# Gate and up layers of a gated feed-forward: three f16 products in place of one fp32 product

## The chip, the cores and the metric

The kernel runs on one core of one Trainium2 chip. The metric is device time in microseconds (us), the median of the runs. A profiled execution of the same kernel gives the trace from which all durations here are taken. Engines are named as the profile names them: PE is TensorE (PEld its weight loads), DVE is VectorE, ACT is ScalarE, POOL is GpSimd, SP is SyncE, whose queue issues most DMAs.

## The reference, cut to what matters

The program is a chain of four blocks over 2048 tokens of width 128, all in fp32: an attention with 16 heads of 64, a feed-forward with ternary weights, an attention with 16 heads of 8 and a Gaussian term, and a linear layer with a low-rank addition. Each block is followed by a residual and a layer norm. The change touches the feed-forward, the second block:

```
def _tlin(x, w, s):
    return jnp.einsum('bsi,oi->bso', x, w) * s
h = jax.nn.silu(_tlin(x, w1_w, w1_s)) * _tlin(x, w2_w, w2_s)
h = jax.nn.gelu(_tlin(h, h1_w, h1_s), approximate=False)
h = jax.nn.gelu(_tlin(h, h2_w, h2_s), approximate=False)
return _tlin(h, w3_w, w3_s)
```

Here w1 (gate) and w2 (up) are 512 x 128, h1 and h2 are 512 x 512, w3 is 128 x 512, and x are the normalised features of the first block. The weights are -8, 0 or 8 in the inputs used.

## The kernel before, in words

The program has three stages, one after the other: the first attention (0 to 826 us of the span), the feed-forward with the projections of the second attention (826 to about 1030 us), and the second attention with the last layer. All order is written out by hand, engine by engine, with semaphores; there is no scheduler at run time.

**First attention.** PE works in 320 turns of scores, row maxima and probabilities times values. At the end of a turn at most one extra operation is placed on PSUM bank ps_y, from a list that a planner fills by due times: projections of the next head pair (`qk`, `v`), sums and outputs (`sum`, `yo`), maxima (`mt`), and the transposes of the feed-forward's weights (`wt`). A `wt` operation is four PE transposes into ps_y (L464), then one ACT copy to the fp32 tile wt (L392), which frees ps_y through semaphore s_yf. For w1 and w2 there is one such operation each, due in the second head pair. The `qk` operations of later head pairs are already made of three f16 products each (L422): weights and features are each split in a high part and the low rest, and the products high x high, high x low and low x high are accumulated in one PSUM bank.

**Feed-forward.** The tokens go through in four chunks of 512 (c = 0 to 3). Per chunk: `to_tokens` (four transposes, L980), `norm` on DVE (statistics, a root on ACT, four scalings, L1202 to L1217), `to_features` (four transposes into ps_t, L986), `features_out` on ACT (copy from ps_t to xt, L1105). Then `gate_up` for o = 0 to 3: one fp32 matmul 128x512 for the gate (L995, bank ps_g) and one for up (L1000, bank ps_u), each bank in two copies. `silu` on ACT (L1112) and `gated` on DVE (L1228) empty them; a gate matmul waits for the silu two steps before, an up matmul for the gated product two steps before. Then `hidden` twice (16 matmuls each per chunk, L1013), `last_layer` (4 matmuls, L1022) and `residual` on DVE. An fp32 matmul stands in the trace as two matmul records.

While chunk c is in its hidden layers, PE also does the second norm of chunk c-1 (`n1`), its projections q, k, v, f for the second attention (`project`), and the first norm of chunk c+1 (`n0`), so that xt of chunk c+1 is ready before its gate layer. DVE does `query`, `key` and `value` for these projections, in this order, ahead of `residual`. In chunk 0 nothing is ahead: the chain norm, to_features, features_out, gate runs in the open. Behind `norm("n0", 0)` DVE has a list of small constants to write (L1264 to L1277), which stand ahead of the first `gated`; two of them feed, by way of SP, the constant rows of the second attention.

The lines of gate_up that the change replaces:

```
pe.matmul(ps_g[n % 2][:, :], wt["w1"][:, 0, o * P:(o + 1) * P], xt[:, CHUNK[c]], start=True, stop=True)
pe.matmul(ps_u[m % 2][:, :], wt["w2"][:, 0, o * P:(o + 1) * P], xt[:, CHUNK[c]], start=True, stop=True)
```

Of the kernel before, what the change touches and what calls it, by code (L numbers as in the profile page):

```python
# [10 lines left out]
ALU = mybir.AluOpType  # L11
# [19 lines left out]
def build(nc, a, out):  # L31
# [7 lines left out]
    NH = HID // P  # L39
    LAYERS = (("w1", NH, 1), ("w2", NH, 1), ("h1", NH, NH), ("h2", NH, NH), ("w3", 1, NH))  # L40
    mid = ExitStack()
    wt = {n: mid.enter_context(nc.sbuf_tensor(f"wt_{n}", [P, i, o * P], F32)) for n, o, i in LAYERS}
    sc = {n: mid.enter_context(nc.sbuf_tensor(f"sc_{n}", [P, o], F32)) for n, o, i in LAYERS}


# [1 line left out]
    with ExitStack() as ctx:  # L47
# [55 lines left out]
        s_xt = sem("s_xt")  # L103
        s_xtc = [sem(f"s_xtc{g}") for g in range(4)]
        s_wst = sem("s_wst")
        s_hx = sem("s_hx")
        s_hw = sem("s_hw")
        s_xs = sem("s_xs")
# [223 lines left out]
        @block.scalar  # L332
        def _(act):
            for n, dst in (("k", wk), ("q", wq), ("v", wv)):
                act.dma_start(dst[:, 0:2, :], a[f"L0_attn_{n.upper()}_w"].rearrange("h m d -> m h d")[:, 0:2, :])\
                    .then_inc(s_ld0[n], 16)
            for g in (1, 3):
                act.wait_ge(s_xt, g + 1)
                act.activation(xt[:, g * QC:(g + 1) * QC], x_bank(g), ACT.Copy).then_inc(s_xtc[g], 1)

            act.wait_ge(s_ld0["k"], 32)
            act.wait_ge(s_ld0["q"], 32)
            for i in range(8):
                n, c = "kq"[i % 2], i // 2
                act.wait_ge(s_pj, i + 1)
                act.activation(hi[n][:, 0, c * QC:(c + 1) * QC], ps_e[:, i % 4 // 2, i % 2], ACT.Identity,
                               bias=(bk if n == "k" else bq)[:, 0:1]).then_inc(s_pjh, 1)
            for g in range(4):
                act.wait_ge(s_pj, 9 + g)
                act.activation(v[:, 0, 4 * g:4 * g + 4, :].rearrange("p t d -> p (t d)"), ps_e[:, g // 2, g % 2], ACT.Copy)\  # L350
                    .then_inc(s_pjv, 1)

            def exps(turn):
                u, kt = TURNS[turn]
                o = off(u % NQ, kt)
                act.wait_ge(s_st, turn + 1)
                if MASKED[turn]:
                    act.wait_ge(s_mk, MASKED[turn])
                if turn >= RING:
                    act.wait_ge(s_pv, turn - RING + 1)  # L360
                    act.wait_ge(s_ad, ADDED[turn - RING])
                act.activation(probs[:, turn % RING, :, o:], ps_e[:, turn % 2, :, o:], ACT.Exp, scale=1.0 / math.sqrt(D0))\  # L362
                    .then_inc(s_ex, 1)

            def copy_pv(u):
                act.wait_ge(s_pv, FIRST[u + 1])
                if u >= 2:
                    act.wait_ge(s_cx, u - 1)
                act.activation(pv_raw[:, u % 2], ps_o[:, :], ACT.Copy).then_inc(s_oc, 1)  # L369

            def empty(op):
                kind, i, n = op
                if kind == "qk":
                    (p, i), c = divmod(i, 8), i % 8 // 2
                    name = "kq"[i % 2]
                    act.wait_ge(s_yp, n + 1)
                    if p >= 2:
                        act.wait_ge(s_st, TP * (p - 1))
                    act.activation(hi[name][:, p % 2, c * QC:(c + 1) * QC], ps_y[:, :], ACT.Identity,
                                   bias=(bk if name == "k" else bq)[:, p:p + 1]).then_inc(s_hi, 1)  # L380
                elif kind == "v":
                    p, g = divmod(i, 4)
                    act.wait_ge(s_yp, n + 1)
                    if p >= 2:
                        act.wait_ge(s_pv, TP * (p - 1))
                    act.activation(v[:, p % 2, 4 * g:4 * g + 4, :].rearrange("p t d -> p (t d)"), ps_y[:, :], ACT.Copy)\
                        .then_inc(s_yf, 1)
                elif kind == "wt":
                    name, o = FGROUPS[i]
                    out = wt[name][:, 0, :] if o is None else wt[name][:, :, o * P:(o + 1) * P]  # L390
                    act.wait_ge(s_yp, n + 1)
                    act.activation(out, ps_y[:, :] if o is None else ps_y[:, :].rearrange("p (i q) -> p i q", q=P), ACT.Copy)\  # L392
                        .then_inc(s_yf, 1)

            for turn, (u, kt) in enumerate(TURNS):
                exps(turn)
                if turn == 8:
                    act.wait_ge(s_ws, 2)
                    act.dma_start(raw["h1"][:, :, :], a["L0_ffn_h1_w"].rearrange("(t p) i -> p t i", p=P)).then_inc(s_ldf, 16)
                if kt == 1 and u > 0:  # L400
                    copy_pv(u - 1)
                for op in PLAN[turn][1]:
                    empty(op)
            copy_pv(NU - 1)
# [193 lines left out]
        def _(dve):  # L598
# [38 lines left out]
            def empty(op):  # L637
# [9 lines left out]
                elif kind == "qk":  # L647
                    (p, i), c = divmod(i, 8), i % 8 // 2
                    name = "kq"[i % 2]
                    cols = slice(c * QC, (c + 1) * QC)  # L650
                    dve.wait_ge(s_hi, 8 * (p - 1) + i + 1)
                    dve.scalar_tensor_tensor(lo[name][:, p % 2, cols], ps_y[:, :], (bk if name == "k" else bq)[:, p:p + 1],
                                             hi[name][:, p % 2, cols], ALU.add, ALU.subtract).then_inc(s_yf, 1)
                elif kind == "sum":
                    dve.wait_ge(s_yp, n + 1)
                    if i >= 1:
                        dve.wait_ge(s_rb[(i - 1) % 2], 64 * ((i - 1) // 2 + 1))
                    dve.reciprocal(rden[:, :], ps_y[:, 0:P]).then_inc(s_yf, 1)
                elif kind == "yo":
                    cols = slice(i % NQ * QC, (i % NQ + 1) * QC)  # L660
                    dve.wait_ge(s_yp, n + 1)
                    if i >= NQ:
                        dve.wait_ge(s_yf, AT["yo", i - NQ] + 1)
                    else:
                        dve.wait_ge(s_yi, 1)
                    dve.tensor_tensor(yt[:, cols], yt[:, cols], ps_y[:, :], ALU.add).then_inc(s_yf, 1)
# [110 lines left out]
    with ExitStack() as ctx:  # L777
# [17 lines left out]
        rstd = sb("rstd", [P, 4])  # L795
        t1 = sb("t1", [P, 4])
        xn = sb("xn", [P, 4, P])

        w1 = {n: sb(f"l1_{n}", [P, DM]) for n in ("wq", "wk", "wv", "wfq", "wfg")}
        col = {n: sb(f"l1_{n}", [P, 1]) for n in ("bq", "bk", "bfq", "bfg", "up", "uz")}  # L800
# [36 lines left out]
        s_fb = sem("s_fb")  # L837
        s_tp = sem("s_tp")
        s_tf = sem("s_tf")
        s_ve = sem("s_ve")  # L840
        s_rt = sem("s_rt")
        s_g = sem("s_g")
# [129 lines left out]
        def _(pe):  # L972
# [10 lines left out]
            def to_features(norm, c):  # L983
# [2 lines left out]
                    tr = pe.transpose(ps_t[:, t * P:(t + 1) * P], xn[:, t, :] if norm == "n0" else x1t[:, 4 * c + t, :], ident[:, :])  # L986
                tr.then_inc(s_tp, 1)

            def gate_up(c, o):
                n = NH * c + o  # L990
                if o == 0:
                    pe.wait_ge(s_tf, T_AT["n0", c] + 2)
                if n >= 2:
                    pe.wait_ge(s_ga, n - 1)
                pe.matmul(ps_g[n % 2][:, :], wt["w1"][:, 0, o * P:(o + 1) * P], xt[:, CHUNK[c]], start=True, stop=True)\  # L995
                    .then_inc(s_g, 1)
                m = U_W[c, o]
                if m >= 2:
                    pe.wait_ge(s_gu, m - 1)
                pe.matmul(ps_u[m % 2][:, :], wt["w2"][:, 0, o * P:(o + 1) * P], xt[:, CHUNK[c]], start=True, stop=True)\  # L1000
                    .then_inc(s_u, 1)

            def hidden(c, k, o):
                n = 2 * NH * c + NH * k + o
# [93 lines left out]
        def _(act):  # L1098
# [3 lines left out]

            def features_out(norm, c):
                act.wait_ge(s_tp, T_AT[norm, c] + 2)
                act.activation(xt[:, CHUNK[c]], ps_t[:, :], ACT.Copy).then_inc(s_tf, 1)  # L1105

            def silu(c, o):
# [81 lines left out]
        def _(dve):  # L1189
# [8 lines left out]
            def norm(name, c):  # L1198
# [20 lines left out]
                                            ALU.subtract, ALU.mult)  # L1219
                ins.then_inc(s_tf, 1)  # L1220

            def gated(c, o):
                n, m = NH * c + o, U_W[c, o]
                dve.wait_ge(s_u, m + 1)
                dve.wait_ge(s_ga, n + 1)
                if c > 0 and o == 0:
                    dve.wait_ge(s_h, 2 * NH * (c - 1) + NH)
                dve.scalar_tensor_tensor(act_a[:, o, :], ps_u[m % 2][:, :], sc["w2"][:, o:o + 1], gate[:, n % 2, :],  # L1228
                                         ALU.mult, ALU.mult).then_inc(s_gu, 1)
# [31 lines left out]
                ins.then_inc(s_jf, 1)  # L1261

            norm("n0", 0)
            dve.memset(v1[:, :, :, D1:D1 + 1], 1.0)  # L1264
            dve.memset(crow[0:1, 3, :], 1.0).then_inc(s_cr, 1)
            dve.memset(crow[0:1, 4, :], -1.0).then_inc(s_cr, 1)
# [12 lines left out]
            for c in range(NQ):  # L1279
# [6 lines left out]
                if c > 0:  # L1286
                    query(c - 1)
                    key(c - 1)
                    value(c - 1)
                residual(c)  # L1290
            c = NQ - 1
# [562 lines left out]
```

## Time and profile before

| what | us |
|---|---|
| median of 3 runs | 1805.87 |
| lowest and highest run | 1804.33, 1807.78 |
| profiled execution, device time | 1805.38 |
| its span (first to last instruction) | 1803.7 |
| PE busy | 1594.1 |
| DVE busy | 1257.7 |
| ACT busy | 961.3 |
| POOL busy | 670.1 |

The device time holds 1.68 us around the span. Times of instructions count from the span's start. Busy times are sums over the whole span; PE's are modelled and overlap at their ends, so the distance from one matmul's start to the next one's start tells more than a duration does.

### The profile page before, as it was taken

The page shows a single profiled execution, that of the slowest core. Times are in us where ns is not written, and L with a number is a line of the kernel's source. Part 1 is how long each engine was busy: PE and PEld are TensorE (multiplying, and loading weights), DVE is VectorE, ACT ScalarE, POOL GpSimd, SP SyncE. Part 2 cuts the span into 40 slices and gives each one's busy share as a digit, 9 for nine tenths or more (in the row PEclk, how much of TensorE's full clock was granted, in tenths as well). Part 3 has the DMA queues.
Part 4 walks back from the last instruction along what each step waited for, and adds up shares of the span by engine and source line. Part 5 has one row for each costly group of instructions (what it writes and reads, how often), then busy time and mean ns, then how long its engine had stood idle before and what let it go on. Part 6 is the DMA issues. An engine that isn't in the chain of part 4 may idle for free.

```text
span 1803.7 us, 27341 instructions
## 1 busy us (share of the span) xinstructions
PE 1594.1 (88%) x10488; PEld 491.7 (27%) x10488; DVE 1257.7 (70%) x2219; ACT 961.3 (53%) x1109; POOL 670.1 (37%) x408
## 2 busy tenths in 40 slices
PE   6899999999999999996999657888888888888885
PEld 3232323233333323222444311111111111111122
DVE  6767576666666675712332578999999999999964
ACT  3444445444444454442443305777777777777774
POOL 4577877878887878891001010000000000000012
PEclk9999999999999999997999757999999999999998
DMA  4100000000000000001012520111211131111000
GB/s 112 36 8 13 14 13 13 12 8 13 13 7 19 8 19 7 19 7 33 0 36 57 133 60 1 24 23 24 41 24 31 30 46 27 24 23 23 2 2 24
DMA packets 76212, 46.37 MB, mean 26 GB/s; under 512 B 22158, under 2 KB 74930, under 8 KB 76082
## 3 DMA queue, kind: packets, MB, share of 16 engines
q1 hardware_dynamic: 74738, 43.38, 11.4%
q8 instruction: 83, 1.36, 0.3%
q10 hardware_dynamic: 1344, 1.25, 0.2%
q14 instruction: 47, 0.39, 0.1%
HBM read 25.66 MB, written 9.31 MB: 19 GB/s over the span
## 4 chain that ended last, share of the span: by engine, by line
PE 34%; DVE 11%; ACT 5%; DMA 2%; issue 1%; SPq 1%; POOL 0%; DVEq 0%; ACTq 0%; POOLq 0%
PE ps_o L1627 12%; DVE maxpart L1729 7%; PE ps_h L1013 6%; ACT probs L1543 5%; PE ps_x L1581 4%; PE ps_e L1617 3%; PE ps_y L1581 2%; DVE maxpart L1733 2%; DMA qrows<-maxrow 2%; PE ps_g L995 1%; PE ps_u L1000 1%; PE ps_u L1022 1%; PE ps_y L1605 1%; SPq L1465 0%; PE ps_g L1091 0%
## 5 line engine op out<-in xcount | busy, mean ns | idle before, releaser
L1543 ACT ACTIVATE probs<-ps_e 128x1024 f32<-128x1024 f32 x512 | 500.0, 1022 | 206.5 <-PE ps_e L1617 204.0
L328 POOL TENSOR_TENSOR acc<-acc,probs 128x1024 f32<-128x1024 f32 (+3 forms) x256 | 503.0, 1965 | 77.8 <-ACT probs L362 55.1
L362 ACT ACTIVATE probs<-ps_e 128x1024 f32<-128x1024 f32 (+1 forms) x320 | 285.9, 902 | 381.1 <-DVE ps_e L697 129.7
L1729 DVE TENSOR_REDUCE maxpart<-ps_x 128x2 f32<-128x1024 f32 x351 | 428.1, 1220 | 41.5 <-PE ps_x L1581 38.0
L528 PE MATMUL ps_o<-probs,v 128*64 128x512 f32 (+3 forms) x1280 | 308.0, 560 | 0.2 <-ACT pv_raw L369 0.2
L1627 PE MATMUL ps_o<-probs,v 128*9 128x512 f32 x2048 | 268.4, 596 | 28.4 <-ACT probs L1543 28.2
L618 DVE TENSOR_REDUCE maxpart<-ps_x 128x2 f32<-128x1024 f32 x192 | 234.7, 1222 | 74.6 <-PE ps_x L443 74.6
L1508 POOL TENSOR_TENSOR rstd<-veps,power 128x4 f32<-128x4 f32 x8 | 8.1, 1014 | 707.0 <-DVE veps L1782 707.0
L1733 DVE TENSOR_REDUCE maxpart<-ps_y 128x1 f32<-128x512 f32 x322 | 220.4, 685 | 17.9 <-PE ps_y L1581 15.0
L1617 PE MATMUL ps_e<-qrows,krows 62*128 62x512 bf16 x1024 | 219.6, 383 | 12.9 <-ACT probs L1543 7.5
L1581 PE MATMUL ps_x<-krows,qrows 60*128 60x512 bf16 x702 | 152.3, 402 | 77.8 <-DVE maxpart L1729 59.6
L621 DVE CUSTOM_DVE_ANT_0 masked<-ps_x,later 128x128 f32<-128x128 f32 (+3 forms) x256 | 115.0, 487 | 60.8 <-PE ps_x L443 59.5
L1581 PE MATMUL ps_y<-krows,qrows 60*128 60x512 bf16 x322 | 129.1, 401 | 9.6
L443 PE MATMUL ps_x<-k_hi,q_hi 64*128 64x512 f16 (+3 forms) x640 | 112.4, 348 | 22.9 <-DVE maxpart L618 17.6
L493 PE MATMUL ps_e<-q_hi,k_hi 64*128 64x512 f16 (+3 forms) x640 | 115.3, 357 | 0.4 <-ACT probs L362 0.3
L493 PE MATMUL ps_e<-q_lo,k_hi 64*128 64x512 f16 (+3 forms) x640 | 112.1, 347 | 0.0
L493 PE MATMUL ps_e<-q_hi,k_lo 64*128 64x512 f16 (+3 forms) x640 | 112.1, 347 | 0.0
L323 POOL TENSOR_TENSOR acc<-probs 128x1024 f32<-128x1024 f32 x32 | 75.3, 2353 | 97.0 <-ACT probs L362 97.0
L1581 PEld LDWEIGHTS ps_x<-krows,qrows 60*128 60x128 bf16 x702 | 36.1, 94 | 234.4 <-DVE maxpart L1729 209.3
L1617 PEld LDWEIGHTS ps_e<-qrows,krows 62*128 62x128 bf16 x1024 | 58.2, 95 | 112.1 <-ACT probs L1543 78.0
L528 PEld LDWEIGHTS ps_o<-probs,v 128*64 128x64 f32 x1280 | 63.7, 135 | 86.9 <-issue 77.4
L493 PEld LDWEIGHTS ps_e<-q_hi,k_hi 64*128 64x128 f16 x640 | 30.8, 93 | 159.2 <-issue 102.8
(261 smaller groups left out, 1456.4 us busy)
## 6 DMA issues: line engine op xcount, KB each, us to landing
qrows<-q_rows SPq DMA_DIRECT2D x64, 192.0 KB
rbc<-rden SPq DMA_DIRECT2D x128, 64.0 KB, 2.1
q_rows<-parts_q SPq DMA_DIRECT2D x24, 128.0 KB, 2.4
k_rows<-parts_k SPq DMA_DIRECT2D x24, 128.0 KB, 2.4
krows<-k_rows SPq DMA_DIRECT2D x16, 192.0 KB, 5.7
w_rows<-parts_w SPq DMA_DIRECT2D x6, 256.0 KB, 2.5
qrows<-a_rows SPq DMA_DIRECT2D x64, 24.0 KB
qrows<-w_rows SPq DMA_DIRECT2D x64, 24.0 KB
```

The source lines that it names most:

```text
L328: pool.tensor_tensor(acc[:, u % 2, :, o:], acc[:, u % 2, :, o:], probs[:, turn % RING, :, o:], ALU.add)\
L362: act.activation(probs[:, turn % RING, :, o:], ps_e[:, turn % 2, :, o:], ACT.Exp, scale=1.0 / math.sqrt(D0))\
L493: mm = pe.matmul(out[:, h, o:], k_part["k"][rows, p % 2, keys], q_part["q"][rows, p % 2, queries], start=n == 0 and turn % 2 == 0, stop=n ...
L528: mm = pe.matmul(ps_o[D0 * h:D0 * h + D0, o:], v[:, p % 2, kt, D0 * h:D0 * h + D0], probs[:, turn % RING, h, o:], start=kt == 0, stop=kt = ...
L618: dve.reduce_max(maxpart[:, u % 2, :, t, c:c + 1], ps_x[:, :, 0:w], AX.X).then_inc(s_xf, 1)
L621: ins = dve.tensor_tensor_reduce(out=masked[:, h, 0:w], in0=ps_x[:, h, 0:w], in1=later[:, QC - w:QC], scale=1.0, scalar=-3e38, op0=ALU.add ...
L1543: act.activation(probs[:, HG * (turn % 2) + hh], ps_e[:, e % 2], ACT.Exp).then_inc(s_ex, 1)
L1581: return pe.matmul(out, qrows[64 * j:64 * j + R_M, u % 3, c, hh, t * P:(t + 1) * P], krows[64 * j:64 * j + R_M, u // NQ % 2, hh, c * KB:(c ...
L1617: mm = pe.matmul(ps_e[:, e % 2, j], krows[64 * j:64 * j + R_END, u // NQ % 2, hh, at * P:(at + 1) * P], qrows[64 * j:64 * j + R_END, u % 3 ...
L1627: mm = pe.matmul(ps_o[32 * hh:32 * hh + D1 + 1, :], v1[:, TU * j + at, HG * (u // NQ) + hh, :], probs[:, HG * (turn % 2) + hh, j, :], star ...
L1729: dve.reduce_max(maxpart[:, at:at + op[2]], ps_x[:, 0:op[2], :], AX.X).then_inc(s_xf, 1)
L1733: dve.reduce_max(maxpart[:, at:at + 1], ps_y[:, :], AX.X).then_inc(s_yf, 1)
```

## The change

The fp32 tiles of w1 and w2 are replaced by two f16 tiles each (high part and rest). In the first attention ACT writes the high part from ps_y, and DVE then writes the rest, reading ps_y again; ps_y is freed by DVE. In the feed-forward ACT copies ps_t twice, first to x_hi in f16, then to xt in fp32; DVE subtracts x_hi from xt into x_lo (`low_part`). Each gate and up product becomes three f16 matmuls with one accumulation. The third one of the first gate product waits for x_lo. `low_part(0)` stands directly behind norm("n0", 0), and `low_part(c + 1)` between `key` and `value`.

```
-    wt = {n: ... for n, o, i in LAYERS}
+    wt = {n: ... for n, o, i in LAYERS if i > 1}
+    wt_part = {n: [mid.enter_context(nc.sbuf_tensor(f"wt_{n}_{part}", [P, HID], F16)) for part in ("hi", "lo")] for n in ("w1", "w2")}
...
                     act.wait_ge(s_yp, n + 1)
+                    if o is None:
+                        act.activation(wt_part[name][0][:, :], ps_y[:, :], ACT.Copy).then_inc(s_fh, 1)
...
+                elif kind == "wt" and FGROUPS[i][1] is None:
+                    hi_w, lo_w = wt_part[FGROUPS[i][0]]
+                    dve.wait_ge(s_fh, 1 + i)
+                    dve.tensor_tensor(lo_w[:, :], ps_y[:, :], hi_w[:, :], ALU.subtract).then_inc(s_yf, 1)
...
+            def first_layer(out, name, c, o):
+                hi_w, lo_w = [part[:, o * P:(o + 1) * P] for part in wt_part[name]]
+                pe.matmul(out[:, :], hi_w, x_hi[:, :], start=True, stop=False)
+                pe.matmul(out[:, :], lo_w, x_hi[:, :], start=False, stop=False)
+                if name == "w1" and o == 0:
+                    pe.wait_ge(s_xl, c + 1)
+                return pe.matmul(out[:, :], hi_w, x_lo[:, :], start=False, stop=True)
...
                 if o == 0:
-                    pe.wait_ge(s_tf, T_AT["n0", c] + 2)
+                    pe.wait_ge(s_xh, c + 1)
...
-                pe.matmul(ps_g[n % 2][:, :], wt["w1"][:, 0, o * P:(o + 1) * P], xt[:, CHUNK[c]], start=True, stop=True)\
-                    .then_inc(s_g, 1)
+                first_layer(ps_g[n % 2], "w1", c, o).then_inc(s_g, 1)
...
-                pe.matmul(ps_u[m % 2][:, :], wt["w2"][:, 0, o * P:(o + 1) * P], xt[:, CHUNK[c]], start=True, stop=True)\
-                    .then_inc(s_u, 1)
+                first_layer(ps_u[m % 2], "w2", c, o).then_inc(s_u, 1)
...
             def features_out(norm, c):
                 act.wait_ge(s_tp, T_AT[norm, c] + 2)
+                if norm == "n0":
+                    if c > 0:
+                        act.wait_ge(s_u, U_W[c - 1, NH - 1] + 1)
+                    act.activation(x_hi[:, :], ps_t[:, :], ACT.Copy).then_inc(s_xh, 1)
                 act.activation(xt[:, CHUNK[c]], ps_t[:, :], ACT.Copy).then_inc(s_tf, 1)
...
+            def low_part(c):
+                dve.wait_ge(s_tf, T_AT["n0", c] + 2)
+                dve.wait_ge(s_xh, c + 1)
+                dve.tensor_tensor(x_lo[:, :], xt[:, CHUNK[c]], x_hi[:, :], ALU.subtract).then_inc(s_xl, 1)
...
             norm("n0", 0)
+            low_part(0)
...
                     query(c - 1)
                     key(c - 1)
+                if c + 1 < NQ:
+                    low_part(c + 1)
+                if c > 0:
                     value(c - 1)
                 residual(c)
```

## Rows read from the trace of the kernel before

**Rows 1.** The page, parts 1 and 2: busy time; the span in 40 slices.
```profile
PE 1594.1 (88%) x10488; PEld 491.7 (27%) x10488; DVE 1257.7 (70%) x2219; ACT 961.3 (53%) x1109; POOL 670.1 (37%) x408
...
PE   6899999999999999996999657888888888888885
```

**Rows 2.** The chain that ended last, 790 to 960 us: start, duration, what.
```profile
843.40 13.73 PE ps_h L1013 x32
...
875.18 0.86 PE ps_g L995 x2
876.04 0.86 PE ps_u L1000 x2
...
882.05 0.44 PE ps_t L980 x4
```

**Rows 3.** The timeline around one L422 triple: start, duration, engine, line.
```profile
663.14 0.61 PE L422 MATMUL ps_y<-x_sb,wk_hi 128*128 128x512 f16 x2
663.37 0.10 PEld L422 LDWEIGHTS ps_y<-x_sb,wk_lo 128*128 128x128 f16 x1
663.59 0.38 PE L422 MATMUL ps_y<-x_sb,wk_lo 128*128 128x512 f16 x1
...
663.90 0.39 PE L493 MATMUL ps_e<-q_hi,k_hi 64*128 64x512 f16 x2
```

**Rows 4.** The timeline of chunk 0, features to hidden layer.
```profile
832.36 0.27 DVE L1264 MEMSET v<- 128x256 f32 x1 [0.20 <-issue]
...
833.37 0.60 ACT L1105 ACTIVATE xt<-ps_t 128x512 f32<-128x512 f32 x1 [3.61 <-PE ps_t L986]
...
833.99 1.28 ACT L1112 ACT_TABLE_LOAD   x1
...
834.02 2.07 PE L995 MATMUL ps_g<-xt,wt_w 128*128 128x512 f32 x2 [0.69 <-ACT xt L1105]
...
836.26 10.17 SPq L907 DMA_DIRECT2D krows<-crow  x15
...
836.43 0.14 DVE L1277 TENSOR_TENSOR fbias<-l_bfg,l_bfq 128x1 f32<-128x1 f32 x1
...
837.89 0.75 DVE L1228 SCALAR_TENSOR_TENSOR act_a<-ps_u,sc_w,gate 128x512 f32<-128x512 f32 x1 [1.32 <-PE ps_u L1000]
...
843.24 3.17 PE L1013 MATMUL ps_h<-act_a,wt_h 128*128 128x512 f32 x7
```

**Rows 5.** Stretches of chunk 0: length, busy (PE, PEld, DVE, ACT, POOL), PEclk, DMA, GB/s.
```profile
837.00:838.00 1.00, 1.00 (x2) 0.42 (x2) 0.10 (x1) 0.00 (x0) 0.00 (x0) 0.50 0.32 76
838.00:839.00 1.00, 1.00 (x3) 0.31 (x2) 0.65 (x1) 0.00 (x0) 0.00 (x0) 0.71 0.16 25
```

**Rows 6.** Groups by line and shape, 800 to 960 us: busy, mean ns; idle before.
```profile
L1252 DVE TENSOR_TENSOR parts_k<-rest,parts_k 128x512 bf16<-128x512 f32 x2 | 1.4, 691 | 0.1
```

**Rows 7.** The timeline of chunk 1's end, features of chunk 2.
```profile
907.01 3.82 SPq L915 DMA_DIRECT2D q_rows<-parts_q  x6
...
909.74 0.59 ACT L1105 ACTIVATE xt<-ps_t 128x512 f32<-128x512 f32 x1
...
910.55 0.88 DVE L1258 TENSOR_TENSOR v<-ps_j,l_bv 128x128 f32<-128x128 f32 x4 [1.37 <-PE ps_j L1039]
...
913.72 1.02 PE L1042 MATMUL ps_j<-mq,l_wfq 128*128 128x512 f32 x2
...
918.01 1.02 PE L995 MATMUL ps_g<-xt,wt_w 128*128 128x512 f32 x2
```

**Rows 8.** The timeline around the two weight transposes in the first attention.
```profile
203.93 0.60 ACT L392 ACTIVATE wt_w<-ps_y 128x512 f32<-128x512 f32 x1 [0.69 <-PE ps_y L464]
...
204.90 1.23 DVE L618 TENSOR_REDUCE maxpart<-ps_x 128x2 f32<-128x1024 f32 x1 [0.65 <-PE ps_x L443]
...
230.93 0.60 ACT L392 ACTIVATE wt_w<-ps_y 128x512 f32<-128x512 f32 x1 [0.57 <-PE ps_y L464]
...
231.90 1.23 DVE L618 TENSOR_REDUCE maxpart<-ps_x 128x2 f32<-128x1024 f32 x1 [2.38 <-PE ps_x L443]
```

More of the change, by code:

```diff
@@ L41, in build @@
     mid = ExitStack()
-    wt = {n: mid.enter_context(nc.sbuf_tensor(f"wt_{n}", [P, i, o * P], F32)) for n, o, i in LAYERS}
+    wt = {n: mid.enter_context(nc.sbuf_tensor(f"wt_{n}", [P, i, o * P], F32)) for n, o, i in LAYERS if i > 1}
+    wt_part = {n: [mid.enter_context(nc.sbuf_tensor(f"wt_{n}_{part}", [P, HID], F16)) for part in ("hi", "lo")] for n in ("w1", "w2")}
     sc = {n: mid.enter_context(nc.sbuf_tensor(f"sc_{n}", [P, o], F32)) for n, o, i in LAYERS}
@@ L105, in build @@
         s_wst = sem("s_wst")
+        s_fh = sem("s_fh")
         s_hx = sem("s_hx")
@@ L389, in empty @@
                     name, o = FGROUPS[i]
-                    out = wt[name][:, 0, :] if o is None else wt[name][:, :, o * P:(o + 1) * P]
                     act.wait_ge(s_yp, n + 1)
-                    act.activation(out, ps_y[:, :] if o is None else ps_y[:, :].rearrange("p (i q) -> p i q", q=P), ACT.Copy)\
-                        .then_inc(s_yf, 1)
+                    if o is None:
+                        act.activation(wt_part[name][0][:, :], ps_y[:, :], ACT.Copy).then_inc(s_fh, 1)
+                    else:
+                        act.activation(wt[name][:, :, o * P:(o + 1) * P], ps_y[:, :].rearrange("p (i q) -> p i q", q=P), ACT.Copy)\
+                            .then_inc(s_yf, 1)
             for turn, (u, kt) in enumerate(TURNS):
@@ L797, in build @@
         xn = sb("xn", [P, 4, P])
+        x_hi = sb("x_hi", [P, QC], F16)
+        x_lo = sb("x_lo", [P, QC], F16)
         w1 = {n: sb(f"l1_{n}", [P, DM]) for n in ("wq", "wk", "wv", "wfq", "wfg")}
@@ L839, in build @@
         s_tf = sem("s_tf")
+        s_xh = sem("s_xh")
+        s_xl = sem("s_xl")
         s_ve = sem("s_ve")
```

## The prediction

> **What bounds the kernel now.** I read the page first, then the chain that ended last, then the timeline of the stretch that the change touches. The page shows PE busy 88% of the span [rows 1]; in the 40 slices of 45 us the feed-forward is slices 19 to 22, and PE stands at 9, 9 there behind a slow start. The chain of waits says more: from the gate layer of chunk 0 to the last layer of chunk 3 its pieces are PE's alone, one after the other with no piece of another engine between. In [rows 2] the eight gate and up products of chunk 1 follow each other (875.18 to 882.05) and the transposes follow at once. So in chunks 1 to 3 PE sets the pace, and a shorter product moves all that comes after it. The price of one fp32 product is 6.87 / 8 = 0.859 us; its two records of 0.43 us follow each other without a gap.
>
> **The products.** The same three-f16 form runs in the first attention, at L422, with full 128x128 weights and 512 columns. In [rows 3] the first starts at 663.14; the weight load of the third at 663.37 comes with the second's start, and the third starts at 663.59. That is 0.23 and 0.22 us from start to start; the next operation, of another shape, starts 0.31 us later. I take 0.218 us each, 0.655 us for three, since the triples follow each other here in one shape. The bounds are 3 x 0.215 = 0.645 (0.859 / 4: an fp32 product takes as long as four such steps) and 0.76, the whole L422 triple with its change of shape (663.14 to 663.90). A product then gains 0.859 - 0.655 = 0.204 us, between 0.10 and 0.214; the 24 products of chunks 1 to 3 gain 4.9 us, between 2.4 and 5.1.
>
> Behind them nothing must become late. The gated product takes 0.75 us [rows 4], silu no longer, and a step of gate plus up would now be 1.31 us, so ACT and DVE keep pace, and the two copies of each bank hold: the up matmul of step 2 needs the gated product of step 0, which ends about 0.9 us after the up of step 0, while step 1 alone takes 1.31.
>
> **Chunk 0** is the place where something new is late. Here x_hi is the first copy and ends when xt did before, so the first gate matmul starts at about 834.02 as now [rows 4]. xt comes 0.60 later, at 834.58, and low_part takes 0.69 (the subtraction of a 16-bit tile from fp32 at 128x512, [rows 6]), so x_lo is there at 835.33. PE runs at half clock in this stretch: the granted clock is 0.50 to 838 and 0.71 in the us after, a rise near 838.6 [rows 5]. Two f16 matmuls at 0.43 to 0.44 end at 834.9; PE waits 0.45, and gate 0 is through at 835.8, not later than the silu table load that now ends at 835.9. Three products of 1.31 follow (up 0, gate 1, up 1, the last partly at full clock): 839.15, and gate 2 at 839.8.
>
> Behind low_part stand DVE's constants: 832.36 to 836.57 now, without a gap, 4.21 us [rows 4]. They begin 2.97 us later and end at 839.55, where the first gated product stood at 837.89. It ends at 840.33, and up 2 waits for it: PE idles 0.5 us. up 2, gate 3 and up 3 take 1.96, and the hidden layer starts at 842.3 instead of 843.24: **0.9 us gained**, not the 1.6 of the other chunks (or 3 at half clock). As DVE holds the end, a clock that rises 1.3 us later, because of the gap at 834.9, gives the same. Were it to rise as long after the second gap as it now takes from the first gate matmul (838.6 - 834.02 = 4.6), all eight products would run at half clock: 835.8 + 7 x 1.31 = 845, a loss of 1.7. I take +0.9 and keep -1.7.
>
> SP's constant rows begin 2.97 us later as well [rows 4]. 15 of their 28 DMAs take 10.17, so all take 19 and end near 858; SP is next needed at 907.01 [rows 7], so this costs nothing.
>
> **The splits.** In chunks 1 to 3 x_hi and x_lo are made ahead. For chunk 2 the copies would run 909.74 to 910.33 and to 910.93, low_part to 911.7, the gate starts at 918.01 [rows 7]: 6 us of cover. The value step behind low_part on DVE moves from 910.55 to 911.7 and ends at 912.6; projection f at 913.72 waits for it: 1.1 us left. On ACT the next gelu cannot begin before PE leaves that hidden layer at 913.72. If the cover were gone, the second copy and low_part (0.60 + 0.69) would cost up to 1.3 us a chunk.
>
> In the first attention each of the two weight operations adds a subtraction of about 0.69 us on DVE, behind ACT's copy. The copy ends at 204.53, the subtraction at 205.25, and the row maximum that stands at 204.90 is 0.4 late; the second time the same sum gives 232.25 against 231.90 [rows 8]. PE next needs that PSUM bank about when the maximum ends, so I take 0.1 each, 0.2 in all; the bounds are nothing and 1.4 (both subtractions in the open).
>
> **Sum.** 4.9 + 0.9 - 0.2 = 5.6 us off the profiled execution's 1805.38, that is 1799.8. That execution lies 0.49 under the median of 1805.87, so against the median: **1800.3 us**, 0.31% faster.
>
> **A rule weighed against the row.** The third triple record in [rows 3] loads its weights while the second matmul, of the same 128 rows, runs, and its start comes 0.22 us after, so the load is hidden. The Trainium skill says in TensorE: Matmul & The Clock Gate (Part 3, "What overlaps and what doesn't") that a weight load overlaps a running matmul only when the row groups differ. All 96 new matmuls use all rows, so by that rule each would wait for its load. [Rows 3] speak against it, and I give it the small chance below.
>
> **Rivals.**
> 1. *Weight loads in the open, slower.* Three loads where there were two per product, each f16 load about 0.10 us [rows 3]. If they are not hidden between triples that alternate banks, a matmul costs 0.22 + 0.095 = 0.31, as the one matmul behind which the shape changes does, and a triple 0.93 against 0.859. It decides from an exposed 0.07 us per matmul on. Price: 24 x 0.071 = 1.7 more in chunks 1 to 3; in chunk 0 the half-clock triples become about 1.8 and cost 0.5; with 0.2 for the first attention 2.4 slower: 1808.3. Against it: 56 triples of L422 that look like [rows 3], but for one at a change of the clock. Chance 0.06, half of it beyond 0.2%.
> 2. *The triple costs what L422's costs with its change of shape,* 0.76, because the waits between gate and up break the row of loads: 24 x 0.10 + 0.9 - 0.2 = 3.1 us, 1802.8. For it: L422 is never followed by another triple in this trace. Against it: the fp32 products carry the same waits and show no gap [rows 2]. Chance 0.09.
> 3. *Chunk 0 stays at half clock* through its gaps: 4.9 - 1.7 - 0.2 = 3.0 us, 1802.9. For it: two new gaps. Against: they are short, and a later rise hides behind DVE's constants. Chance 0.08.
> 4. *The new DVE work in the first attention moves its dance* of maxima and masks by more than 1.4 us. Two operations of a kind that stands there 56 times as `qk`. 1801.5 to 1803; chance 0.04.
>
> The forecast has 0.73. **The range:** the forecast's own bounds are 5.1 + 1.0 = 6.1 us less to some 4 less; the runs before spread over 3.5 us, so the low end is 1798.0, and rivals 2 and 3 need 1803.5 at the other end; outside lie rival 1 and a few odd cases. What a measurement of this kernel can tell from no change is about 0.2%, 3.6 us: 1802.26 and below counts as faster. That is the forecast and a little of the rest, 0.74; rivals 2 and 3, most of 4 and half of 1 are the same, 0.22; slower 0.04.
>
> **What would show it.** In the changed trace: gate and up starts 0.65 us apart per product in chunks 1 to 3 (0.76: rival 2, 0.93: rival 1); eight products in 5.25 us instead of 6.87; a gap before the third f16 matmul of chunk 0 of about 0.45 us, filled by x_lo, and one before up 2 by the gated product; the clock's rise between 838.5 and 840; the first gated product at 839.6; hidden of chunk 0 at 842.3; the end of the first attention where it was. The prediction is wrong if the gaps in chunk 0 are longer, if value or low_part stands in the chain of waits, or if a later stage starts earlier by 5 us and ends at the old time.

## The result, and the profile after

The changed kernel takes 1799.55 us (median of 7 runs, 1797.98 to 1799.86), the kernel before 1805.70 (median of 7, 1804.33 to 1807.78): ratio 0.9963, 95% interval 0.9951 to 0.9974. The forecast was 1800.3. The profiled execution took 1797.98 us with a span of 1796.3; it lies 1.57 under its own median, where the profiled execution before lay 0.32 under its own (1805.38 against 1805.70). Its span is 7.4 under the one before, 1.25 more than the 6.15 between the medians. So some 1.2 us of the difference of the two traces has to be set aside first.

The chain that ended last, of the changed kernel, chunk 1 (start, duration, what; L1003, L1004 and L1007 are high x high, low x high and high x low):

```profile
841.35 13.73 PE ps_h L1031 x32
...
873.12 0.22 PE ps_g L1003
873.34 0.22 PE ps_g L1004
873.56 0.22 PE ps_g L1007
873.77 0.22 PE ps_u L1003
...
878.09 0.22 PE ps_u L1007
878.30 0.44 PE ps_t L992 x4
```

This answers to [rows 2]. Eight products take 878.30 - 873.12 = 5.18 us where they took 6.87, a product 0.647 where it took 0.859. Nothing but PE stands between them.

The timeline of chunk 0 of the changed kernel answers to [rows 4]:

```profile
832.17 0.60 ACT L1126 ACTIVATE x_hi<-ps_t 128x512 f16<-128x512 f32 x1 [3.61 <-PE ps_t L998]
...
832.82 0.61 PE L1003 MATMUL ps_g<-x_hi,wt_w_hi 128*128 128x512 f16 x1 [0.69 <-ACT x_hi L1126]
...
833.22 0.63 PE L1004 MATMUL ps_g<-x_hi,wt_w_lo 128*128 128x512 f16 x1
...
833.29 0.69 DVE L1247 TENSOR_TENSOR x_lo<-xt,x_hi 128x512 f16<-128x512 f32 x1 [2.33 <-ACT xt L1127]
...
834.03 0.61 PE L1007 MATMUL ps_g<-x_lo,wt_w_hi 128*128 128x512 f16 x1 [0.18 <-DVE x_lo L1247]
...
838.25 0.14 DVE L1305 TENSOR_TENSOR fbias<-l_bfg,l_bfq 128x1 f32<-128x1 f32 x1
...
838.42 1.41 DVE L1255 SCALAR_TENSOR_TENSOR act_a<-ps_u,sc_w,gate 128x512 f32<-128x512 f32 x2
...
838.81 0.38 PE L1007 MATMUL ps_g<-x_lo,wt_w_hi 128*128 128x512 f16 x1
839.23 0.10 PEld L1003 LDWEIGHTS ps_u<-x_hi,wt_w_hi 128*128 128x128 f16 x1 [0.53 <-DVE act_a L1255]
...
839.89 0.38 PE L1003 MATMUL ps_g<-x_hi,wt_w_hi 128*128 128x512 f16 x1
839.89 0.10 PEld L1004 LDWEIGHTS ps_g<-x_hi,wt_w_lo 128*128 128x128 f16 x1
...
840.10 0.38 PE L1004 MATMUL ps_g<-x_hi,wt_w_lo 128*128 128x512 f16 x1
...
841.18 5.31 PE L1031 MATMUL ps_h<-act_a,wt_h 128*128 128x512 f32 x12
```

The third matmul starts at 834.03, about 0.4 after PE was through with the second; the gated product starts at 838.42 behind the constants; up 2 starts at 839.23, 0.2 later than gate 2 would have let it; the hidden layer starts at 841.18. In the middle one sees a weight load (839.89) begin with the matmul before it and the next matmul start 0.21 later.

The granted clock there (same columns as [rows 5]; the third number from the right is the share of TensorE's full clock of 2.4 GHz, and 0.50 is its lower level of 1.2):

```profile
837.00:838.00 1.00, 1.00 (x4) 0.45 (x3) 0.96 (x3) 0.69 (x1) 0.00 (x0) 0.50 0.00 0
838.00:839.00 1.00, 1.00 (x5) 0.25 (x3) 0.96 (x5) 0.00 (x0) 0.00 (x0) 0.76 0.00 0
```

0.76 over that microsecond puts the rise at 838.48, 5.66 after the first gate matmul; before it was 838.58 and 4.56.

Where the time went, by distances between the same points of the two traces (us):

| stretch | before | after | difference |
|---|---|---|---|
| span's start to the first weight transposes | 203.24 | 201.68 | -1.56 |
| first to second weight transposes | 26.99 | 27.00 | 0.0 |
| from there to the first transposes of the feed-forward | 596.66 | 597.01 | +0.35 |
| first feature copy to hidden layer of chunk 0 | 9.87 | 9.01 | -0.86 |
| from there to the residual of chunk 3 (before: starts 1003.32) | 160.08 | 155.02 | -5.06 |

The last two rows are the change: 5.92 us. The first row is no part of it, as the first experiment shows. The third lies within what executions differ by: in the eight profiles here with at most one subtraction per weight operation that stretch is 596.65 to 597.11, and the three of 597.0 and more are those whose granted clock stands at 0.50 for 6.8 us near its end (here 794.1 to 800.9; in the other five for 3.4 us or not at all). The rows add up to 7.13 us. The rest of the 7.4 lies behind the residual of chunk 3, where the ten profiles differ by 1.0 us.

The weight operation of the first attention, after, answers to [rows 8]:

```profile
202.38 0.60 ACT L394 ACTIVATE wt_w_hi<-ps_y 128x512 f16<-128x512 f32 x1 [0.69 <-PE ps_y L468]
...
203.00 0.69 DVE L661 TENSOR_TENSOR wt_w_lo<-ps_y,wt_w_hi 128x512 f16<-128x512 f32 x1 [0.31 <-ACT wt_w_hi L394]
...
203.61 1.22 DVE L622 TENSOR_REDUCE maxpart<-ps_x 128x2 f32<-128x1024 f32 x1
```

The subtraction stands there, the row maximum is 0.27 later against the transposes than it was, and the second weight transposes still come 27.0 us behind the first.

### The profile page after: what moved, and what is told of

Its sections match the earlier page's. It is cut to its first block, busy times and chain, and to the rows that moved or that the text cites. A ratio compares the mean times of both kernels' runs of the same rounds, so it can differ in the third digit from the quotient of the medians.

```text
span 1796.3 us, 27420 instructions
## 1 busy us (share of the span) xinstructions
PE 1590.1 (89%) x10520; PEld 488.2 (27%) x10520; DVE 1261.0 (70%) x2225; ACT 963.0 (54%) x1113; POOL 669.9 (37%) x408
## 3 DMA queue, kind: packets, MB, share of 16 engines
q10 hardware_dynamic: 1344, 1.25, 0.2%
## 4 chain that ended last, share of the span: by engine, by line
PE 34%; DVE 11%; ACT 5%; DMA 2%; issue 2%; SPq 1%; POOL 0%; DVEq 0%; ACTq 0%; POOLq 0%
PE ps_o L1658 13%; DVE maxpart L1760 7%; PE ps_h L1031 6%; ACT probs L1574 5%; PE ps_x L1612 4%; PE ps_e L1648 3%; PE ps_y L1612 2%; DVE maxpart L1764 2%; DMA qrows<-maxrow 2%; PE ps_u L1040 1%; PE ps_y L1636 1%; SPq L1496 0%; PE ps_g L1109 0%; PE ps_x L1701 0%; PE ps_j L1062 0%
```

## The experiments

Medians and intervals, each against runs of the kernel before on the same chip:

| run | median us | before us | ratio | 95% interval |
|---|---|---|---|---|
| the change, again | 1800.01 | 1806.14 | 0.9965 | 0.9952 to 0.9977 |
| splits only | 1806.35 | 1806.58 | 0.9999 | 0.9990 to 1.0007 |
| low_part late | 1802.79 | 1806.58 | 0.9979 | 0.9970 to 0.9988 |
| subtraction fourfold | 1806.05 | 1806.58 | 0.9995 | 0.9987 to 1.0004 |
| subtraction twofold | 1800.13 | 1806.14 | 0.9966 | 0.9953 to 0.9978 |
| constants late | 1799.77 | 1806.14 | 0.9963 | 0.9951 to 0.9976 |
| two products | 1793.65 | 1806.58 | 0.9927 | 0.9915 to 0.9940 |
| two products, constants late | 1792.69 | 1806.14 | 0.9926 | 0.9913 to 0.9940 |

**The change again.** No edit.

> The changed kernel once more. Theory (what the first profile shows earlier by 1.6 us before the first weight operation is the landing of the first loads of x and changes from execution to execution; the gain of 5.9 us lies in the feed-forward): stretch from the first weight transposes to the gate of chunk 0 as in the first profile within 0.3 us, feed-forward from gate 0 to the residual of chunk 3 within 0.1, time about 6 us under the kernel before. Rival (the change makes the start faster): the first weight transposes again near 201.7, where the kernel before has 203.2.

The first weight transposes stand at 204.28, later than before the change. In the three traces the second group of x's transposes, which waits for a load of x, shows a part of the reason:

```profile
6.79 1.11 PE L537 MATMUL ps_x<-ident,x_sb 128*128 128x128 f32 x4 [1.17 <-DMA x_sb<-in_L_attn_x]
```

in the kernel before,

```profile
6.31 1.11 PE L541 MATMUL ps_x<-ident,x_sb 128*128 128x128 f32 x4 [0.55 <-DMA x_sb<-in_L_attn_x]
```

in the changed kernel's first profile, and in the second one

```profile
7.36 1.11 PE L541 MATMUL ps_x<-ident,x_sb 128*128 128x128 f32 x4 [1.68 <-DMA x_sb<-in_L_attn_x]
```

The same program waited 0.55 us for that load in one execution and 1.68 in another. By this the group starts 1.05 us later (6.31 and 7.36), which is less than half of the 2.60 us between the first weight transposes of these two traces. The rest comes behind it, with PE's pace: the product that follows for the queries of the first head pair takes 1.08 us in the first and 1.61 in the second (1.91 in the kernel before), and further on the granted clock stands at 0.50 for 17.1 us between 29 and 68 in the first, for 20.5 between 28 and 70 in the second. In the ten profiles of the study the first weight transposes start between 201.7 and 205.5. From there to the gate of chunk 0 it is 630.78 us, where the first profile had 631.14: 0.36 less, just outside the 0.3 that the theory allowed, and without the 6.8 us at the lower clock near 797. Chunk 0 took 9.02 us and the rest of the feed-forward 155.01, as in the first profile. The rival falls: the start is no part of the change.

**Splits only.** Fp32 products with all the splitting work; ACT writes the weights to the fp32 tile again, DVE subtracts from there, and the gate waits for xt (the cut shows only the products and the wait of ACT):

```
-                pe.matmul(out[:, :], hi_w, x_hi[:, :], start=True, stop=False)
...
-                return pe.matmul(out[:, :], hi_w, x_lo[:, :], start=False, stop=True)
+                return pe.matmul(out[:, :], wt[name][:, 0, o * P:(o + 1) * P], xt[:, CHUNK[c]], start=True, stop=True)
...
-                        act.wait_ge(s_u, U_W[c - 1, NH - 1] + 1)
+                        act.wait_ge(s_xl, c)
```

> All the splitting work of the change stays (x_hi on ACT, x_lo on DVE, the extra subtraction per weight operation in the first attention), but gate and up are single fp32 products as before, so the split tiles are not used by PE. Theory (the gain is the products alone; the splits cost only in chunk 0): the gate of chunk 0 waits for xt, now the second copy, 0.5 us later than before, chunks 1 to 3 take 6.87 us for eight products as before, the first attention is unchanged: 1805.7 + 0.5 = 1806.2 us, between 1805.7 and 1807. Rival (the splits cost time in every chunk or in the first attention, and the products gained more than 5.1): over 1807.5.

The time cannot be told from the kernel before. In the trace chunk 0 takes 10.10 us from the first feature copy to the hidden layer (before 9.87), the rest of the feed-forward 160.07 (160.08), the stretch between the weight operations 27.00. The splits cost 0.23 us in chunk 0, half of what the theory said, and nothing elsewhere.

```profile
834.25 0.60 ACT L1121 ACTIVATE x_hi<-ps_t 128x512 f16<-128x512 f32 x1 [3.62 <-PE ps_t L998]
...
835.39 2.07 PE L1002 MATMUL ps_g<-xt,wt_w 128*128 128x512 f32 x2 [1.17 <-ACT xt L1122]
...
844.35 4.03 PE L1026 MATMUL ps_h<-act_a,wt_h 128*128 128x512 f32 x9
```

The timeline of that run shows the gate 1.14 after x_hi's start, as it now waits for xt; before it was 0.65 after xt's start, so that the gate is 0.49 later, as the theory said. But the clock rises where it did against the first copy (5.18 us behind it, 5.21 before): the 0.49 us is lost at 0.50 of the clock and costs half of that.

**Two products.** Left out: low weights x high features. In the inputs used the weights are -8, 0 or 8, which f16 holds exactly, so that this product adds zeros; with other weights it would be missing.

```
-                pe.matmul(out[:, :], lo_w, x_hi[:, :], start=False, stop=False)
```

> The changed kernel without the product low weight x high features: two f16 matmuls per product. Theory (an f16 matmul costs its stream, 0.2155 us, and nothing else): chunks 1 to 3 lose 24 x 0.2155 = 5.2 us, chunk 0 loses 0.65 (gate 3, up 2, up 3 at full clock; the earlier ones end behind DVE's constants anyway): 1799.55 - 5.8 = 1793.7 us, eight products in 3.45 us. Rival (with a step of gate plus up at 0.86 us, silu and gated product, 0.69 and 0.75, become the bound): eight products take over 4 us and the time stays above 1795.5.

Chunks 1 to 3 take 150.09 us to the residual instead of 155.02, 4.93 less (5.2 expected), and chunk 0 takes 8.37 instead of 9.01, 0.64 less (0.65 expected). Eight products of chunk 1 take 3.53 us, 0.08 over the pure stream: up 2 and up 3 now wait a little for the gated product. An f16 matmul costs its 0.2155 us and nothing else, down to the point where DVE is next.

**low_part late.** The subtraction for the next chunk behind the residual:

```
-                if c + 1 < NQ:
-                    low_part(c + 1)
                 if c > 0:
                     value(c - 1)
                 residual(c)
+                if c + 1 < NQ:
+                    low_part(c + 1)
```

> The changed kernel with low_part(c + 1) moved behind residual(c), so that its cover of 6 us is gone. Theory: residual ends 0.75 us after the gate layer may start, x_lo is there 0.65 later, the third matmul of each of chunks 1 to 3 waits about 1.0 to 1.1 us and all after it moves: 1799.55 + 3.2 = 1802.7 us. Rival (as the gap in chunk 0, the wait hides behind silu and the gated products): within 0.6 of 1799.55.

The stretch from chunk 0's hidden layer to the residual of chunk 3 grows from 155.02 to 158.58, 1.19 us a chunk, and the time is 2.9 us (0.16%) over the changed kernel's by the ratios. The timeline of one chunk's start in that run:

```profile
917.68 0.38 PE L1003 MATMUL ps_g<-x_hi,wt_w_hi 128*128 128x512 f16 x1
...
917.88 0.75 DVE L1261 SCALAR_TENSOR_TENSOR yt<-ps_u,sc_w,xt 128x512 f32<-128x512 f32 x1 [6.41 <-PE ps_u L1040]
917.89 0.38 PE L1004 MATMUL ps_g<-x_hi,wt_w_lo 128*128 128x512 f16 x1
...
918.55 0.68 DVE L1247 TENSOR_TENSOR x_lo<-xt,x_hi 128x512 f16<-128x512 f32 x1
...
919.29 0.39 PE L1007 MATMUL ps_g<-x_lo,wt_w_hi 128*128 128x512 f16 x1 [1.01 <-DVE x_lo L1247]
```

PE waits for x_lo and nothing takes the wait up again. So the place of low_part, ahead of value, is what makes it free; the rival falls.

**The subtraction fourfold.** Three more subtractions into spare tiles at each of the two weight operations:

```
+                    for r in range(3):
+                        dve.tensor_tensor(spare[:, 3 * i + r, :], ps_y[:, :], hi_w[:, :], ALU.subtract)
                     dve.tensor_tensor(lo_w[:, :], ps_y[:, :], hi_w[:, :], ALU.subtract).then_inc(s_yf, 1)
```

> The changed kernel with the subtraction for the low weights done four times at each of the two weight operations of the first attention (three times into spare tiles), 1.85 us more on DVE each. Theory (one subtraction is free because it stands in idle time of DVE of 0.65 and more, and the fourfold is not): PE waits for the bank and for the row maxima about 1.3 us each time, 1799.55 + 2.6 = 1802.2, between 1801 and 1803.5. Rival (the first attention has slack of 2 us per turn there, POOL sets the pace): within 0.5 of 1799.55.

Both were wrong: by the ratios it costs 5.8 us, and the trace has 30.16 us between the weight transposes (27.00) and 600.41 behind them (597.0): 3.2 and 3.4. The first place, as timeline and then as stretches of 1 us:

```profile
206.29 0.68 DVE L665 TENSOR_TENSOR wt_w_lo<-ps_y,wt_w_hi 128x512 f16<-128x512 f32 x1
206.89 1.22 DVE L624 TENSOR_REDUCE maxpart<-ps_x 128x2 f32<-128x1024 f32 x1
...
207.02 0.28 PE L461 MATMUL ps_y<-ident,rowmax 128*16 128x128 f32 x1 [1.33 <-DVE wt_w_lo L665]
...
209.00 2.08 PE L435 MATMUL ps_y<-wv,xt 128*128 128x128 f32 x8
```

```profile
207.00:208.00 1.00, 0.98 (x7) 0.30 (x7) 1.00 (x1) 0.00 (x0) 0.00 (x0) 1.00 0.00 0
208.00:209.00 1.00, 0.90 (x8) 0.40 (x7) 0.97 (x7) 0.90 (x1) 0.00 (x0) 0.59 0.00 0
209.00:210.00 1.00, 1.00 (x6) 1.00 (x5) 0.02 (x2) 0.71 (x2) 0.80 (x1) 0.50 0.02 4
210.00:211.00 1.00, 1.00 (x6) 0.78 (x4) 0.00 (x0) 0.00 (x0) 1.00 (x1) 0.50 0.02 4
211.00:212.00 1.00, 1.00 (x9) 0.38 (x8) 0.00 (x0) 0.60 (x1) 0.55 (x1) 0.70 0.00 0
```

PE waits 1.33 us for the bank, as expected, but then its clock falls from 208.2 to 211.6, and the eight value matmuls at 209.00 take 2.08 instead of 1.16. Of the 3.16 us at this place 1.33 are the wait itself, and 1.8 come behind it, with the lower clock. The second place looks the same, with a wait of 1.61 and the clock at 0.50 from 238.9 to 242.3.

**The subtraction twofold.** The same edit with one spare subtraction, to tell the clock from a plain price per subtraction.

> The changed kernel with the subtraction for the low weights done twice (once into a spare tile) at each of the two weight operations, 0.61 us more on DVE each. Theory (the fourfold one cost 3.2 us each time because a PE wait of 1.3 to 1.6 us was followed by some 2 to 3 us at half clock; a wait of half a us leaves the clock up): about 0.5 us each time, granted clock 1.00 behind both, 1 us in all. Rival (each 0.61 us costs a third of the fourfold's extra, about 1.0 each): 2.1 us in all. Second rival (there is still cover): under 0.2.

The weight transposes are 27.47 apart, +0.47, and behind them 597.27, which is 0.6 over the five profiles with no more than 3.4 us at the lower clock near the end of that stretch, as this one has (596.65 to 596.70). That is 1.1 us in the trace, and no difference to the change that the times can show.

The timeline behind the second place, and the stretch around it:

```profile
236.53 0.39 PE L449 MATMUL ps_x<-k_hi,q_hi 64*128 64x512 f16 x2 [0.41 <-DVE maxpart L624]
```

```profile
236.00:238.00 2.00, 1.59 (x12) 0.39 (x10) 1.51 (x2) 0.00 (x0) 1.86 (x2) 1.00 0.00 0
```

Behind a PE wait of 0.41 the clock stays at 1.00. The first theory holds, and both rivals (2.1 us, under 0.2) are out in the trace: the fourfold run's price is wait plus clock. It also shows how little cover there was: one subtraction is free, half a us more is not.

**Constants late.** DVE's list of constants behind the four gated products of chunk 0:

```
             norm("n0", 0)
             low_part(0)
-            dve.memset(v1[:, :, :, D1:D1 + 1], 1.0)
...
-            dve.wait_ge(s_fb, 1)
...
                 for o in range(NH):
                     gated(c, o)
+                if c == 0:
+                    constants()
```

> The changed kernel with DVE's list of constants moved behind the four gated products of chunk 0. Theory (in chunk 0 the clock, not DVE, holds nearly all: the up matmul of step 2 waited only 0.2 us for the gated product): from x_hi's start to the hidden layer 8.8 us instead of 9.0, the time within 0.4 of the changed kernel. Rival (the 2.97 us by which the constants were moved cost chunk 0 the 0.7 us by which it gains less than another chunk): 8.3 us or less.

Chunk 0 takes 8.78 us instead of 9.01, as the theory said, and the rival (8.3 or less) is out. up 2 no longer waits (841.31, 841.52), and the clock is the bound: 0.50 until nearly 841. Timeline and stretch of that run:

```profile
841.31 0.38 PE L1007 MATMUL ps_g<-x_lo,wt_w_hi 128*128 128x512 f16 x1
841.52 0.38 PE L1003 MATMUL ps_u<-x_hi,wt_w_hi 128*128 128x512 f16 x1
```

```profile
840.00:841.00 1.00, 1.00 (x4) 0.41 (x3) 0.00 (x0) 0.46 (x1) 0.00 (x0) 0.53 0.00 0
```

But the theory's ground for it, that the clock and not DVE holds chunk 0, does not fit the traces. In the run with the subtraction twofold the clock rises earlier, at 841.70, 4.6 us after the first gate matmul at 837.14 instead of 5.66, and up 2 starts no sooner (L1007 is high x high there):

```profile
841.00:842.00 1.00, 1.00 (x5) 0.34 (x4) 0.96 (x3) 0.44 (x1) 0.00 (x0) 0.65 0.11 30
```

```profile
843.55 0.39 PE L1007 MATMUL ps_u<-x_hi,wt_w_hi 128*128 128x512 f16 x1 [0.58 <-DVE act_a L1259]
```

That is 6.41 us after the first gate matmul, the same 6.41 as in the changed kernel, and the hidden layer stands 8.36 after it in both. With the earlier clock PE only waits longer for DVE, 0.74 us instead of 0.21 beyond the pure stream. So DVE's constants hold the end of chunk 0, and the late clock is the next bound, 0.23 us behind: at this clock moving the constants gains no more than that.

**Two products and constants late.** Both edits above; the same product is left out.

> Two products per layer (the low weights are left out) and DVE's constants behind chunk 0's gated products. Theory (with two products PE reaches the up matmul of step 2 earlier and waited 1.17 us for DVE there): from x_hi's start to the hidden layer 7.3 us instead of 8.4, 1.1 us less than two products alone, ratio to the kernel before about 0.992. Rival (the clock rises that much later, so that PE gains nothing): 8.2 to 8.4 us.

Chunk 0 takes 7.30 us, the rest 150.08. With two products the constants do hold PE: in the run without this edit up 2 stood behind a wait of 1.17 us,

```profile
842.73 0.39 PE L1003 MATMUL ps_u<-x_hi,wt_w_hi 128*128 128x512 f16 x1 [1.17 <-DVE act_a L1254]
```

and here the hidden layer starts 6.65 us after the first gate matmul at 833.40, where there it was 7.71:

```profile
840.05 6.17 PE L1030 MATMUL ps_h<-act_a,wt_h 128*128 128x512 f32 x14
```

1792.69 us is the fastest of the study, 7.3 under the change on the same chip. What it gains over two products alone shows in the trace (1.07 us); by the times on two chips, 0.9926 and 0.9927, it can't be told.

## Why the prediction came out, step by step

- *PE sets the pace in chunks 1 to 3.* Shown: the chain after is PE's alone, and what was taken off the products came off the stretch, with three products, with two, and added again with a late x_lo.
- *The price of the product.* 0.655 was taken, 0.647 measured. 24 products were to gain 4.9 us and gained 5.06. The difference is the 0.008 us per product by which 0.218 us a matmul, taken from the 0.22 and 0.23 of the L422 triple, was too dear. Rival 2 (0.76) is out.
- *Weight loads.* Rival 1 (0.93) is out: in the stream of loads and matmuls of chunks 1 to 3, all of the same 128 rows, the starts are 0.2155 us apart, and each load lies under the matmul before it. The Trainium skill's sentence (TensorE: Matmul & The Clock Gate, Part 3, "What overlaps and what doesn't") that a load overlaps only when the row groups differ does not hold for these 72 matmuls; by it a product would have cost about 0.93.
- *Chunk 0.* 0.9 forecast, 0.86 measured, and the points on the way were met: the gap of 0.45 (0.4), the first gated product 5.6 us after the first gate matmul (5.6). The step "DVE holds the end" held: up 2 starts 6.41 us after the first gate matmul in all six profiles of kernels with the f16 products and the constants in their place (6.3 forecast), with the clock's rise anywhere from 4.57 to 5.69 us after it. The size of PE's wait missed: 0.5 us forecast, 0.2 measured, because the clock rose 1.1 later after the first gate matmul than before. The forecast had said that a later rise gives the same as long as DVE holds the end, and it was right by a margin of 0.2 us: with a rise some 0.4 us later still, the clock would have set the time (an estimate; the 0.2 us of wait are worth 0.4 at half clock). The run with the constants moved gains only 0.23 for this reason. Rival 3, half clock through all eight products, did not come: the loss of 1.7 is out.
- *Splits free in chunks 1 to 3.* Shown twice: splits only leaves that stretch unchanged, and a late low_part costs 1.19 a chunk. That this is near the 1.3 given as the price without cover is chance: the 1.3 was for the second copy and the subtraction together, and in that run only the subtraction lost its cover, behind the residual.
- *Weight operations in the first attention.* 0.2 forecast, 0.0 measured (27.0 us between the two, before and after, and 596.65 behind them in the second profile against 596.66). That the cover is thin was not seen: 0.61 more on DVE costs about half a us at each place.
- *The median.* 5.6 us forecast between the two medians, 6.15 measured, of which the trace gives 5.9 to the feed-forward; the last 0.2 are within the spread of the runs. The terms missed by 0.16, -0.04 and 0.2 us, so that no large errors cancel in the sum.

What stays open: why the clock rises later in chunk 0 in most runs. The new gap in front of the third matmul does not do it: the run with the subtraction twofold has the same gap (the third matmul 1.21 us after the first in both) and the rise 4.57 us after the first gate matmul, as before the change. What differs is how long ahead of the gate the lower clock begins: 18.2 us in the changed kernel, 19.3 in that run and in the kernel before, and 18.2 to 19.9 in the ten profiles; it then lasts 23.89 us in each of them, with and without the change. What sets its beginning against the gate no run here shows.

## What to carry to other kernels

Price a replaced matmul by the distance from start to start of the same form elsewhere in the trace, with full tiles and equal shapes, and only then ask what stands beside it: here the product came out within 0.01 us. Split work is free where it is issued ahead of its chunk, and the first chunk, which has nothing ahead of it, needs a count of its own, engine by engine, with the clock. A low part that is zero by the nature of the weights need not be multiplied: leaving that product out gained about as much again as the whole change.

## What was not expected of the hardware

A PE wait of 1.33 us in the middle of dense work was followed by 3.4 us at the lower clock (0.50, that is 1.2 of 2.4 GHz, from 208.2 to 211.6), and the wait of 1.61 at the second place by about as long; waits of 0.4 us left the clock at 1.00. So the same 0.61 us of DVE work cost nothing the first time, about half a us at each place the second time, and with two more of its kind 3.2 to 3.4 us. And the start moves whole traces of one program by up to 2.6 us (first weight transposes at 201.68 and 204.28), 1.05 of it by the landing of a load and the rest behind it, so that two profiles are compared by distances within a stretch, not by times from the start.
